# Self-attention in a decoder layer: VectorE's normalised input and low part placed ahead of mixing and gates, gates and weight splitting placed in other head steps

## The chip, the core and the metric

The kernel runs on one core of one Trainium2 chip, as one program for all its engines: TensorE (PE), VectorE (DVE), ScalarE (ACT), GpSimd (POOL) and the queue that issues transfers (SP). The metric is device microseconds (us) from launch to end, the median of several runs. Less is better.

## What is computed

One decoder layer on `x` of 16 sequences x 256 tokens x 128 features: a self-attention with three branches, a cross-attention to 64 context tokens, and a mixture of 8 experts of which each token takes two. Each of the three adds its result to `x`. The change touches only the self-attention stage, whose core is this:

```python
def _layernorm(x, axis=-1, eps=1e-05):
    m = jnp.mean(x, axis=axis, keepdims=True)
    v = jnp.var(x, axis=axis, keepdims=True)
    return (x - m) / jnp.sqrt(v + eps)
...
    q = (h @ w_qc @ w_qup).reshape(b, t, H, D).transpose(0, 2, 1, 3)
    q = _rmsnorm(_apply_partial_rope(q, cos, sin), g_qnorm)
    k = _rmsnorm(_apply_partial_rope(h @ w_k, cos, sin), g_knorm)
    v = h @ w_v
...
    g = jax.nn.sigmoid(q @ w_gate + b_gate)
    g = g / jnp.clip(g.sum(-1, keepdims=True), 1e-06)
    mixed = g[..., 0:1] * comp_out + g[..., 1:2] * sel_out + g[..., 2:3] * sw_out
...
x = x + _L0_attn_ref(_layernorm(x, axis=-1), ...)
```

Here `h` is the normalised input, `H` = 8 heads and `D` = 64. `comp_out` attends to the means of 8 blocks of 32 tokens, `sel_out` to chosen blocks and `sw_out` to a window of 64 tokens; the gates `g` mix the three.

## The kernel before

The stage works on one sequence (called a batch, `b`) at a time, with all its 256 tokens on chip. Its main loop runs 8 times and handles two batches in each pass (`par` 0, then 1). A batch is cut into eight head steps, `h` = 0 to 7. Each engine has a program of its own that goes through the same head steps, and each executes its program strictly in the written order; between engines there are semaphore waits. So the order of the calls in `tensor`, `vector`, `scalar` and `gpsimd` is the schedule, written out by hand. There is no planner.

In the head steps of batch `b` three batches are in work at once: the attention of `b` and of `b + 1` (scores, exponentials, values), the front of `b + 1` (normalised and transposed queries and keys, gates' inputs), and the early part of `b + 2`. The early part is what the change is about. It runs through four engines:

- VectorE, `dve_early(..., "hn")`: the normalised input `a_hn` = (x - mean) * rstd, two instructions (line 1305); it needs `a_rstd` from GpSimd.
- TensorE, `pe_early(..., "hT")` in head step 4: two transposes of `a_hn` into the PSUM bank X (line 1418). Ahead of them in TensorE's program stand, in the same head step, the value projection of `b + 1` (line 1459), the values (line 1656) and the row sums (line 1668); the first of these waits until VectorE has made all four mixing products.
- ScalarE, `act_early(..., "hT")` in head step 4: the copy of X rounded to 16 bits, `a_hThi` (line 1500). Ahead of it in ScalarE's program stands `act_tail(b + 1, par, 0)`, the exponential `a_ea` of `a_dx` (line 1733), which waits for VectorE's `a_dx`.
- VectorE, `dve_early(..., "hTlo")`: the low part, `a_hTlo` = X - `a_hThi` (line 1310).
- TensorE, `pe_early(..., "q")` in head step 5: six matmuls with 512 columns that project the queries from `a_hThi` and `a_hTlo` (line 1424). In its program they stand behind the scores (lines 1578, 1579) and the transposed scores called keys (lines 1629 to 1637) of that head step.

The other pieces of VectorE's program that the change moves or moves past:

- `dve_tail(..., 3)`, the mixing: four products `a_mixm` (line 1718) that each wait for a pair of matmuls (line 1773) in PSUM, and one addition (line 1721).
- `dve_gates`: ten instructions (lines 1398 to 1407) that make the gates `a_gate` and the block probabilities `a_pcs`. They are read in head steps 0 and 1 of the next batch.
- `dve_tail(b + 1, par, 0)`: three lines (1690 to 1693) that make `a_dx`.
- `dve_max`: the row maxima of one head's scores (lines 1589 to 1592); two heads in each of head steps 1, 2, 5 and 6. TensorE may not overwrite a score bank before them. Behind the last two comes `dve_shift` (lines 1600 to 1605, ending in `a_nm`), for which TensorE's transposes in head steps 3 and 7 (line 1613) wait.
- `split_expert(..., 1)`, once in a pass, at `par` 0: the low part of an expert's first weight, `W1lo` (line 2344). SP loads the next expert's weight only after it, and after the last load it starts filling a table in HBM (line 2328).

The order in VectorE's program around the change, in head steps 3 to 5 and 7:

```python
                    if h == 3:
                        self.dve_tail(dve, b, 1 - par, 3)
                        self.dve_early(dve, st, b + 2, "hn")
                        self.dve_front(dve, None, b + 1, 1 - par, "kc")
                    if h == 4:
                        self.dve_gates(dve, b, par)
                        self.dve_tail(dve, b + 1, par, 0)
                    if h == 5:
                        self.dve_early(dve, st, b + 2, "hTlo")
                        if par == 0:
                            self.k.split_expert(dve, i, 1)
```

The two maxima of head step 5 are issued at the start of that step, so ahead of `"hTlo"`.

Of the kernel before, what the change touches and what calls it, by code (L numbers as in the profile page):

```python
# [313 lines left out]
class Experts:  # L314
# [135 lines left out]
    def vector(self, dve):  # L450
        st = Steps(dve, self.step)
        e = []
        dve.wait_ge(self.k.router.pos_ready.sem, self.k.router.rounds + 1)
        for t in range(-2, self.NT):
            if t >= 0 and t % 8 == 0:
                e += self.values(mybir.EngineType.DVE, self.k.router.tabE, t)
            self.dve_low(dve, t + 2)
            if t >= 0:
                self.dve_rows(dve, st, t, e[t])
        self.combine(dve, st)  # L460
# [654 lines left out]
class SelfAttention:  # L1115
# [764 lines left out]
    def vector(self, dve):  # L1880
        st = Steps(dve, self.early_step)
        rope, qn = Steps(dve, self.rope_step), Steps(dve, self.qn_step)
        self.ms_steps = Steps(dve, self.ms_step)
        self.kc_steps, self.cg_steps = Steps(dve, self.kc_step), Steps(dve, self.cg_step)
        self.gate_steps, self.dx_steps = Steps(dve, self.gate_step), Steps(dve, self.dx_step)
        self.shift_steps, self.tail_steps = Steps(dve, self.shift_step), Steps(dve, self.tail_step)
        for what in ("stats", "hn", "hTlo"):
            self.dve_early(dve, st, 0, what)
        self.clear_probs(dve)
        for what in ("ms_q", "ms_k"):  # L1890
            self.dve_early(dve, st, 0, what)
        self.k.vector_later(dve)
        self.dve_front(dve, rope, 0, 0, "rope")
        self.dve_front(dve, qn, 0, 0, "qn")
        self.dve_front(dve, None, 0, 0, "QSlo")
        self.k.clear_later(dve)
        for what in ("kc", "vc", "cg"):
            self.dve_front(dve, None, 0, 0, what)
        for h in range(4):
            self.dve_max(dve, 0, h)  # L1900
        self.dve_early(dve, st, 1, "stats")
        self.dve_shift(dve, 0, 0, 0)
        self.dve_shifted(dve, 0, 0)
        for what in ("hn", "hTlo", "ms_q", "ms_k"):
            self.dve_early(dve, st, 1, what)
        self.dve_front(dve, rope, 1, 1, "rope")
        self.dve_tail(dve, 0, 1, 0)
        dve.wait_ge(self.k.x_loaded[1], 16)
        dve.wait_ge(self.k.consts_ready, 3)
        dve.wait_ge(self.k.cleared, 3)  # L1910
        with dve.Fori(0, self.k.B // 2) as i:
            for par in range(2):
                b = i * 2 + par
                for h in range(self.H):
                    u, j = h // 4, h % 4
                    nb, npar, nu = (b, par, 1) if u == 0 else (b + 1, 1 - par, 0)
                    if j == 3:
                        self.dve_shifted(dve, nb, nu)
                    for x in ((), (0, 1), (2, 3), ())[j]:
                        self.dve_max(dve, nb, 4 * nu + x)  # L1920
                    if j == 2:
                        self.dve_shift(dve, nb, npar, nu)
                    if h == 0:
                        self.dve_front(dve, qn, b + 1, 1 - par, "qn")
                        self.dve_early(dve, st, b + 2, "stats")
                        if par == 0:
                            self.k.split_expert(dve, i, 0)
                        self.dve_front(dve, None, b + 1, 1 - par, "QSlo")
                    if h == 1:
                        self.dve_tail(dve, b, 1 - par, 2)  # L1930
                    if h == 3:
                        self.dve_tail(dve, b, 1 - par, 3)
                        self.dve_early(dve, st, b + 2, "hn")
                        self.dve_front(dve, None, b + 1, 1 - par, "kc")
                    if h == 4:
                        self.dve_gates(dve, b, par)
                        self.dve_tail(dve, b + 1, par, 0)
                    if h == 5:
                        self.dve_early(dve, st, b + 2, "hTlo")
                        if par == 0:  # L1940
                            self.k.split_expert(dve, i, 1)
                    if h == 7:
                        self.dve_early(dve, st, b + 2, "ms_q")
                        self.dve_early(dve, st, b + 2, "ms_k")
                        self.dve_front(dve, rope, b + 2, par, "rope")
                        self.dve_tail(dve, b, 1 - par, 6)
                        self.dve_front(dve, None, b + 1, 1 - par, "vc")
                        self.dve_front(dve, None, b + 1, 1 - par, "cg")
        for j in (2, 3, 6):
            self.dve_tail(dve, self.k.B, 1, j)  # L1950

# [582 lines left out]
```

## Time and profile before

| | us |
|---|---|
| median of 3 runs | 1446.78 |
| fastest and slowest of them | 1429.13 and 1453.4 |
| profiled execution, its own time | 1446.46 |
| its span, first to last instruction | 1444.7 |
| the stage's main loop within it | from about 65 to 718 |

The profiled execution is timed at 1446.46 us, of which 1.8 us lie around the span. All durations below come from it. The times within the trace count from the start of the span. "Granted clock" is the share of TensorE's full clock that the chip allowed in a stretch: 1.00 is 2.4 GHz and 0.50 is 1.2 GHz, and values between are a mixture of the two over the stretch. "Idle before" is the time in which the engine stood ahead of an instruction, with the instruction that ended the wait. Over the whole span the mean granted clock was 0.874.

The rows have these columns. Waits: engine and line that waited, what it waited for, us in total, times, longest us. Timeline: start and duration in us, engine, line, operation, output and inputs with shapes, count (a row with x2 spans two instructions), idle time before. Windows: the stretch and its length in us, then busy us and instructions of TensorE (in the last group of that view also of its weight loads, VectorE, ScalarE and GpSimd), the granted clock, the share and GB/s of the transfers.

### The profile page before, as it was taken

The numbers are of one execution on the slowest core, as the hardware profiler recorded it, in microseconds if no ns is written. First come the engines' busy times: TensorE is split into PE (matmuls) and PEld (weight loads), VectorE is DVE, ScalarE is ACT, GpSimd is POOL, SyncE is SP. The second block draws the span as 40 slices with busy tenths as digits, with TensorE's granted clock in tenths as the row PEclk, the third lists the DMA queues.
The fourth block names the chain that finished last, engine by engine and source line by source line (L and its number), as shares of the span: only waits on it lengthen the run. The fifth ranks groups of instructions, "written<-read, shape, count | busy, mean of one in ns | idle before, by whom it ended". The sixth has DMA issues, their size and how long they took to land.

```text
span 1444.7 us, 37192 instructions
## 1 busy us (share of the span) xinstructions
PE 1161.6 (80%) x13562; PEld 794.8 (55%) x13651; DVE 944.5 (65%) x3517; ACT 576.7 (40%) x1305; POOL 319.8 (22%) x422
## 2 busy tenths in 40 slices
PE   2699888989888898969868888888888888469992
PEld 1366556655555565646545555555555555258882
DVE  4677677767667677747746777767777677523334
ACT  1244343433344343424314554454544445145551
POOL 6221011111111011111210003212032120435552
PEclk9999899888889899979958998789987899589996
DMA  4000000000000000999000000000000000022225
GB/s 103 1 9 2 9 1 3 9 2 9 2 9 2 10 1 3 201 179 174 3 4 2 2 2 15 7 8 15 0 15 6 9 15 0 21 58 68 70 73 182
DMA packets 61205, 47.04 MB, mean 33 GB/s; under 512 B 6318, under 2 KB 55377, under 8 KB 60577
## 3 DMA queue, kind: packets, MB, share of 16 engines
q1 hardware_dynamic: 56496, 36.71, 12.7%
q0 software_dynamic: 4592, 8.60, 1.9%
q8 instruction: 95, 1.56, 0.5%
q14 instruction: 22, 0.17, 0.0%
HBM read 17.57 MB, written 28.64 MB: 32 GB/s over the span
## 4 chain that ended last, share of the span: by engine, by line
PE 54%; DVE 26%; issue 10%; DMA 4%; ACT 2%; POOL 2%; SPq 1%; DVEq 0%; POOLq 0%; ACTq 0%
PE ps L1656 4%; DVE x_mneg L778 4%; PE ps L768 4%; PE ps L1579 3%; PE ps L686 3%; PE ps L1424 3%; DMA f_xs<-sorted_rows 3%; PE ps L380 3%; PE ps L1785 3%; PE ps L849 3%; PE ps L1632 2%; PE ps L1634 2%; PE ps L818 2%; PE ps L1637 2%; PE ps L1578 2%
## 5 line engine op out<-in xcount | busy, mean ns | idle before, releaser
L838 ACT ACTIVATE x_E<-ps 128x512 f32<-128x512 f32 x256 | 153.4, 609 | 72.1 <-PE ps L818 70.0
L777 DVE TENSOR_REDUCE x_mneg<-ps 128x1 f32<-128x192 f32 x262 | 92.5, 353 | 103.7 <-PE ps L762 102.3
L768 PE MATMUL ps<-x_QM,x_KT 32*128 32x256 f16 (+2 forms) x771 | 108.7, 251 | 26.9 <-DVE x_QM L803 14.5
L778 DVE TENSOR_REDUCE x_mneg<-ps 128x1 f32<-128x320 f32 x262 | 125.9, 481 | 0.0
L1555 POOL TENSOR_TENSOR a_rope<-a_qraw,rope_sb 128x144 f32<-128x144 f32 x36 | 18.0, 500 | 486.6 <-ACT a_sq L1511 486.6
L768 PE MATMUL ps<-x_KT,x_QT 24*128 24x192 f16 (+1 forms) x524 | 111.2, 295 | 0.8 <-issue 0.8
L1675 ACT COPY a_OT<-ps 128x448 f32<-128x448 f32 x65 | 34.6, 532 | 192.0 <-PE ps L1656 192.0
L1645 ACT ACTIVATE a_E<-ps 128x512 f32<-128x512 f32 x128 | 77.0, 601 | 73.4 <-PE ps L1637 73.3
L478 POOL DMA_INDIRECT expert_rows<-f_ost,f_idu x78 | 76.8, 984 | 78.4 <-DVE f_ost L447 62.3
L768 PEld LDWEIGHTS ps<-x_QM,x_KT 32*128 32x128 f16 x771 | 54.7, 96 | 68.2 <-issue 31.6
L1589 DVE TENSOR_REDUCE a_mneg<-ps 128x2 f32<-128x256 f32 x132 | 55.3, 419 | 56.0 <-PE ps L1579 55.8
L1579 PE MATMUL ps<-a_KT,a_QT 128*64 128x128 f16 (+3 forms) x660 | 86.8, 243 | 2.2 <-issue 0.6
L1656 PE MATMUL ps<-a_E,a_V 128*64 128x64 f32 (+2 forms) x1300 | 85.3, 287 | 0.0
L1632 PE MATMUL ps<-a_mT,select 32*128 32x256 f16 (+2 forms) x387 | 53.3, 247 | 36.9 <-issue 28.3
L849 PE MATMUL ps<-x_E,x_V 128*10 128x256 f32 (+2 forms) x1560 | 80.4, 346 | 0.0
L818 PE MATMUL ps<-maskk_x,identB 128*128 128x64 bf16 (+1 forms) x771 | 78.6, 215 | 0.0
L762 PE MATMUL ps<-maskq_x,identB 128*128 128x128 bf16 x524 | 77.9, 234 | 0.0
L1656 PEld LDWEIGHTS ps<-a_E,a_V 128*64 128x64 f32 x1300 | 71.3, 157 | 11.3 <-issue 2.0
L380 PE MATMUL ps<-W2f,f_h 128*128 x624 | 75.9, 275 | 0.0
L1579 PEld LDWEIGHTS ps<-a_KT,a_QT 128*128 128x128 f16 (+1 forms) x660 | 44.5, 105 | 55.0 <-issue 44.3
L380 PEld LDWEIGHTS ps<-W2f,f_h 128*128 128x128 f32 x624 | 72.7, 192 | 0.4
L444 DVE TENSOR_TENSOR f_o<-ps,b_all 128x256 f32<-128x256 f32 x39 | 16.6, 425 | 81.4 <-PE ps L380 81.4
(363 smaller groups left out, 2932.0 us busy)
## 6 DMA issues: line engine op xcount, KB each, us to landing
sorted_rows<-pad_row SPq DMA_DIRECT2D x8, 2080.0 KB, 32.4
f_xs<-sorted_rows SPq DMA_DIRECT2D x39, 130.0 KB, 2.2
f_y<-expert_rows SPq DMA_DIRECT2D x4, 1024.0 KB, 8.1
ffn_raw<-in_L_ffn_W_dram SPq DMA_DIRECT2D x8, 256.0 KB, 2.6
out_dram<-f_y SPq DMA_DIRECT2D x8, 256.0 KB, 5.3
expert_rows<-f_ost,f_idu POOLq DMA_INDIRECT x78
sorted_rows<-r_rows,r_posu POOLq DMA_INDIRECT x64, 2.3
ctx_all<-in_ctx_dram SPq DMA_DIRECT2D x1, 512.0 KB, 6.5
```

The costliest lines, as they stand in the source:

```text
L380: last = pe.matmul(k.ps[:, 6 + g, s * P:(s + 1) * P], self.h32[:, g, c, s * P:(s + 1) * P], w2, start=(c == 0 and s == 0), stop=(c == self ...
L762: last = pe.matmul(self.s_bank(h)[:, at:at + P], self.k.identB[:, :], self.k.maskq_x[:, :], start=False, stop=True, skip_group_check=True)
L768: pe.matmul(out, weights, moving, start=start, stop=False, skip_group_check=True)
L777: dve.tensor_reduce(m[:, 0:1], S[:, 0:192], AX.X, ALU.max, negate=True)
L778: dve.tensor_reduce(m[:, 1:2], S[:, 192:512], AX.X, ALU.max, negate=True)\
L818: last = pe.matmul(self.t_bank(h)[:, at:at + n], self.k.identB[:, :], self.k.maskk_x[:, m:m + n], start=False, stop=True, skip_group_check ...
L838: act.activation(self.E32[:, u % 2, h % 4, :], self.t_bank(h), ACT.Exp).then_inc(self.exp_done.sem, 1)
L849: last = pe.matmul(self.o_bank(half)[32 * j:32 * j + self.VW, (u % 2) * 256 + q0:(u % 2 + 1) * 256], self.V32[:, par, c, 4 * u + j, :], se ...
L1579: mm = lambda out, q, keys, stop=False: pe.matmul(out, Q[:, q], K[:, keys], start=False, stop=stop)
L1632: pe.matmul(T[:, at:at + n], k.select[:, 2 * h + wo, :], mT[:, q0:q0 + n], start=False, stop=False)
L1645: act.activation(self.E32[:, h, :], self.t_bank(h), ACT.Exp).then_inc(self.exp_done.sem, 1)
L1656: last = pe.matmul(self.O[D * j:D * j + D, w * 256 + q0:w * 256 + q0 + n], self.V32[:, par, o, :], self.E32[:, 2 * p + j, at:at + n], star ...
```

## The change

Only the order of VectorE's program in the main loop is changed; the programs of the other engines are the same, row for row, and nothing is computed differently.

```diff
                     if h == 3:
+                        self.dve_early(dve, st, b + 2, "hn")
                         self.dve_tail(dve, b, 1 - par, 3)
-                        self.dve_early(dve, st, b + 2, "hn")
                         self.dve_front(dve, None, b + 1, 1 - par, "kc")
                     if h == 4:
+                        self.dve_tail(dve, b + 1, par, 0)
+                        self.dve_early(dve, st, b + 2, "hTlo")
+                    if h == 5:
                         self.dve_gates(dve, b, par)
-                        self.dve_tail(dve, b + 1, par, 0)
-                    if h == 5:
-                        self.dve_early(dve, st, b + 2, "hTlo")
-                        if par == 0:
-                            self.k.split_expert(dve, i, 1)
                     if h == 7:
...
                         self.dve_front(dve, None, b + 1, 1 - par, "vc")
                         self.dve_front(dve, None, b + 1, 1 - par, "cg")
+                        if par == 0:
+                            self.k.split_expert(dve, i, 1)
```

First place: VectorE, head step 3, between the copy of the transposed shifts (`a_mT`) and the mixing products (`a_mixm`); the difference of the two programs. `REGISTER_ALU` and `ISA` rows prepare a wait or an address.

```order
 L1619 COPY a_mT<-ps 32x256
+L1303 REGISTER_ALU
+L1305 TENSOR_SCALAR a_hn<-x_all,a_mv,a_rstd 128x128 x2
 L1717 ISA
 L1718 TENSOR_TENSOR a_mixm<-a_OT,ps 128x512
```

The normalisation `a_hn` stood behind the addition of line 1721 and now stands ahead of the first product.

Second place: VectorE, from head step 4 to the first maxima of head step 5 (`a_mneg`). Before, the last two rows of the gates are followed by `a_n` and `a_dx`, and then by the maxima:

```order
L1406 TENSOR_TENSOR a_gcl<-a_gate,a_cl 128x16
L1407 TENSOR_TENSOR a_pcs<-a_EX,a_gcl 128x128
L1690 TENSOR_TENSOR a_n<-a_nm 128x16
L1691 TENSOR_TENSOR a_n<-a_nm 128x16
L1693 TENSOR_TENSOR a_dx<-a_n,a_nm 128x32 x2
L1587 ISA
L1589 TENSOR_REDUCE a_mneg<-ps 128x2
L1591 TENSOR_REDUCE a_mneg<-ps 128x1
```

Now, from the last row of the block means (`a_kcg`) on:

```order
L1363 SCALAR_TENSOR_TENSOR a_kcg<-a_kc,a_kcg 128x8
L1690 TENSOR_TENSOR a_n<-a_nm 128x16
L1691 TENSOR_TENSOR a_n<-a_nm 128x16
L1693 TENSOR_TENSOR a_dx<-a_n,a_nm 128x32 x2
L1310 TENSOR_TENSOR a_hTlo<-ps,a_hThi 128x256
L1587 ISA
L1589 TENSOR_REDUCE a_mneg<-ps 128x2
L1591 TENSOR_REDUCE a_mneg<-ps 128x1
```

The ten gate instructions moved from ahead of `a_dx` to behind the two heads' maxima of head step 5, and `a_hTlo` moved from behind these maxima to directly behind `a_dx`.

Third place: VectorE at `par` 0, the end of head step 7 and the start of the next batch (`a_qn`, the normalised queries); the difference of the two programs.

```order
 L1387 TENSOR_TENSOR a_EX<-a_czr,a_cm 128x16x8
 L1389 TENSOR_TENSOR a_EX<-sink,a_cm 128x16
+L2343 REGISTER_ALU
+L2344 REGISTER_ALU
+L2344 SCALAR_TENSOR_TENSOR W1lo<-ffn_raw,W1hi 128x512
 L1341 TENSOR_TENSOR a_qn<-a_qraw,a_rq 128x18x32
 L1343 TENSOR_TENSOR a_qn<-a_rope,a_rq 128x18x32
```

`W1lo` stood behind `a_hTlo` in head step 5 and now stands between the end of one batch and the first work of the next.

## Rows read from the trace of the kernel before

**Rows 1.** The waits of PE in the main loop, 65 to 718 us.
```profile
PE ps L1424 <- DVE a_hTlo L1310: 34.6, 16, 2.6
PE ps L1632 <- issue: 28.3, 9, 8.8
```

**Rows 2.** The timeline of all engines, head steps 4 and 5, one batch.
```profile
289.26 0.43 PE L1418 MATMUL ps<-identF,a_hn 128*128 128x128 f32 x2
...
289.67 0.30 DVE L1398 TENSOR_REDUCE a_cl<-a_EX 128x16 f32<-128x144 f32 x1
...
291.73 0.39 PE L1637 MATMUL ps<-a_QT,a_KT 128*128 128x128 f16 x5
...
292.24 0.17 DVE L1690 TENSOR_TENSOR a_n<-a_nm 128x16 f32<-128x16 f32 x1
...
292.54 0.29 DVE L1693 TENSOR_TENSOR a_dx<-a_n,a_nm 128x32 f32<-128x32 f32 x2
...
292.86 0.26 ACT L1733 ACTIVATE a_ea<-a_dx 128x64 f32<-128x64 f32 x1 [3.74 <-DVE a_dx L1693]
293.03 0.35 ACT L1500 CAST a_hThi<-ps 128x256 f16<-128x256 f32 x1
...
294.20 0.42 DVE L1310 TENSOR_TENSOR a_hTlo<-ps,a_hThi 128x256 f16<-128x256 f32 x1
...
294.68 0.39 PE L1424 MATMUL ps<-WQ_hi,a_hThi 128*128 128x512 f16 x1 [2.56 <-DVE a_hTlo L1310]
```

**Rows 3.** PE and granted clock from L1424 to L1474, all 16 batches.
```profile
97.45:107.48 10.03, 9.88 (x102) 1.00 0.11 26
133.07:143.10 10.03, 9.88 (x102) 1.00 0.01 2
...
255.06:269.09 14.03, 13.88 (x101) 0.67 0.05 19
294.68:306.28 11.60, 11.45 (x101) 0.85 0.01 1
...
sum 189.78, PE 187.40; mean PE 11.71
```

**Rows 4.** The timeline of DVE, head step 3, the same batch.
```profile
282.94 0.28 DVE L1619 COPY a_mT<-ps 32x256 f16<-32x256 f16 x1 [0.38 <-PE ps L1613]
283.75 1.29 DVE L1718 TENSOR_TENSOR a_mixm<-a_OT,ps 128x512 f32<-128x512 f32 x2 [0.53 <-PE ps L1773]
...
287.96 0.60 DVE L1305 TENSOR_SCALAR a_hn<-x_all,a_mv,a_rstd 128x128 f32 x2
```

**Rows 5.** The timeline of DVE and PE, first batch at full clock, head step 6.
```profile
99.62 0.42 DVE L1589 TENSOR_REDUCE a_mneg<-ps 128x2 f32<-128x256 f32 x1 [1.63 <-PE ps L1579]
...
101.92 0.24 DVE L1605 TENSOR_TENSOR a_nm<-a_mst 128x8 f32<-128x8 f16 x2
...
103.25 0.28 PE L1613 MATMUL ps<-ident,a_mst 128*32 128x128 f16 x2
```

**Rows 6.** The timeline of DVE and PE, the split and the next batch's start.
```profile
254.91 0.68 DVE L2344 SCALAR_TENSOR_TENSOR W1lo<-ffn_raw,W1hi 128x512 f32 x1
...
275.86 0.69 DVE L1353 TENSOR_TENSOR a_QS<-a_qn,a_QS 128x512 f16<-128x512 f32 x1
...
277.36 1.06 PE L1444 MATMUL ps<-ident,a_QS 128*128 128x128 f16 x16
...
282.62 0.28 PE L1613 MATMUL ps<-ident,a_mst 128*32 128x128 f16 x2 [0.19 <-DVE a_nm L1605]
283.34 0.59 PE L1773 MATMUL ps<-a_cT,spread 32*128 32x256 f16 x4 [0.44 <-ACT a_cT L1739]
```

**Rows 7.** PE and granted clock, two batches, keys of step 4 to L1424.
```profile
124.32:131.86 7.54, 7.48 (x109) 5.46 (x110) 7.09 (x26) 1.37 (x5) 0.00 (x0) 0.78 0.01 2
285.93:292.12 6.19, 6.13 (x109) 4.24 (x110) 5.81 (x19) 0.77 (x2) 0.00 (x0) 1.00 0.01 3
```

**Rows 8.** The timeline of PE, the wait that follows the first of these.
```profile
133.07 0.39 PE L1424 MATMUL ps<-WQ_hi,a_hThi 128*128 128x512 f16 x1 [1.21 <-DVE a_hTlo L1310]
```

## The prediction, made before the changed kernel was run

> **What bounds the kernel now.** I read the waits first, then the timeline around the longest one, then the granted clock around it. In the main loop TensorE's largest wait is for `a_hTlo`: 34.6 us in 16 waits, one in every batch, none over 2.6 us [rows 1]. The second, 28.3 us, is put down to "issue" ahead of line 1632; it falls at the loop's jump back, has nothing to do with VectorE, and I leave it as it is.
>
> The timeline shows why `a_hTlo` is late [rows 2]. TensorE transposed `a_hn` by 289.69 (289.26 + 0.43), so the input of `a_hThi` was there. But ScalarE made `a_hThi` only at 293.03, directly behind `a_ea`, and `a_ea` had waited 3.74 us for `a_dx`. VectorE had spent 289.67 to 292.24 on the ten gate instructions and made `a_dx` only then. After that it took two heads' maxima before `a_hTlo` at 294.20. TensorE was through with its keys at 292.12 (291.73 + 0.39) and stood until 294.68, that is 2.56 us. The reader is to see that neither VectorE's nor ScalarE's total load makes this wait: it is the place of `a_dx` and of `a_hTlo` in VectorE's program.
>
> The third view is the clock. From the query projection (line 1424) to the transposes of line 1474 TensorE does the same work in each batch. At clock 1.00 this leg takes 10.03 us; behind a wait of 2.56 us it took 14.03 us at 0.67 and 11.60 us at 0.85 [rows 3]. So TensorE does not only stand; after standing it runs at 1.2 GHz for part of the leg. The 16 legs sum to 189.78 us, against 16 x 10.03 = 160.48 us, so the low clock behind these waits costs 29.3 us.
>
> **The change, part by part.**
>
> *`a_dx` and `a_hTlo` ahead of gates and maxima.* I move the instructions of [rows 2]. `a_hn` leaves the stretch ahead of `a_ks`, so the block means end some 0.5 us earlier: 289.67 becomes about 289.2 (0.60 for two instructions, less the overlap of about 0.1 with the neighbours). `a_n` and `a_dx` take 0.59 us (292.24 to 292.83) and end at 289.8. ScalarE then runs `a_ea` at once and `a_hThi` 0.17 us behind its start, as in the rows: 289.97 to 290.32, and the transposes of 289.69 are done by then. VectorE stands some 0.6 us, and `a_hTlo` ends near 290.8. TensorE arrives at 292.12. The wait of 2.56 us is gone with about 1.3 us to spare. I therefore count the whole 34.6 us, and with the wait its cause for the low clock in the leg: 29.3 us. Together 63.9 us.
>
> *What stands behind the new wait.* VectorE now waits for `a_hThi` at the head of its queue, with the maxima of head step 5, the gates, the maxima of step 6 and the shift behind it. The maxima start at 290.8 instead of 292.75 and end near 292.3. The scores that they free are overwritten in head step 6, behind the six projections, at 292.12 + 1.3 or later, so nothing waits.
>
> *The gates in head step 5.* 2.57 us, now 292.3 to 294.9. Here VectorE used to stand. In the batch at full clock the maxima of step 6 started 2.17 us after the projection's start (99.62 - 97.45), `a_nm` was done at 102.16 and TensorE took the shift at 103.25 [rows 3, 5], a cover of 1.09 us. With the projection at 292.12 the maxima could start at 294.3 and start at 294.9: 0.6 us late, within the cover. Cost nothing; if the cover were gone, 0.6 us in each of 16 batches, 10 us.
>
> *`a_hn` ahead of the mixing.* Two instructions, 0.60 us. VectorE stood 0.53 us ahead of the first product, behind the copy of `a_mT` [rows 4], so some 0.05 us are left over: 16 x 0.05 = 0.8 us, if all of that reaches TensorE. If `a_hn` hid nothing it would be 16 x 0.60 = 9.6 us.
>
> *`W1lo` at the batch boundary.* 0.68 us in 8 batches, now ahead of `a_qn`. It delays the low queries, done at 276.55 (275.86 + 0.69) where TensorE wants them at 277.36: cover 0.81 us [rows 6]. Farther on VectorE runs without a gap into `a_nm`, for which TensorE stood 0.19 us; but behind that it stood 0.44 us for ScalarE [rows 6], which takes up most of the delay, and `a_hn` and the first product come later by the same. Bounds 0 and 8 x 0.68 = 5.4 us; I take 0, since the wait for ScalarE is the nearest row. SP's queue: the next weight is wanted a whole pass later, and the table fill starts later by the rest of one batch, with no wait behind it in this loop.
>
> *A clock that falls elsewhere.* The low level also occurs without this wait. In one batch it came in head step 4: 7.54 us for a stretch that took 6.19 us at 1.00, so 1.35 us [rows 7]. That batch's wait for `a_hTlo` was 1.21 us instead of 2.56, just 1.35 less [rows 8]: the wait hid it. Two more of the 16 waits were short in this way. My sum keeps these three. Without the waits such a fall is no longer hidden. Bounds: none in 16 batches (3 x 1.35 = 4 us better) and all 16 (13 x 1.35 = 17.6 us worse). The nearest row says that it is seldom; I take two more, 2.7 us. At the seven jumps the low level may be shorter or longer by half the difference of two legs, (14.03 - 11.60) / 2 = 1.2 us [rows 3], 8.5 us either way; I take 0.
>
> The sum against the profiled execution: 1446.46 - 34.6 - 29.3 + 0.8 + 2.7 = 1386.1, rounded to 1386 us. That execution lies 0.3 us under the median of its kernel's runs, which spread from 1429 to 1453, so about 17 below and 7 above.
>
> **The rivals.**
>
> *The wait goes, the low clock stays, in whole or by half.* The chip grants the low level in other places instead. For it speaks that one batch had the low level in head step 4, with no such wait ahead [rows 7]; against it, that the leg behind the short wait of 1.21 us ran at 1.00 [rows 3, 8]. If all of it stays: 1446.5 - 34.6 + 0.8 = 1413 us. If half of the 29.3 us stays: 1413 - 14.6 = 1398 us. A rule of the Trainium skill leans to this side: "TensorE: Matmul & The Clock Gate", section "What's actually happening", has it that for modelling, the clock's ramp is worth under 1% of a typical kernel's span. By that page an estimate of what can come back is at most 14.5 us, and of the time 1446.5 - 34.6 - 14.5 + 0.8 = 1398 us. The trace does not bear the rule out: the 29.3 us of these legs alone are 2.0% of the time [rows 3].
>
> *The wait moves to the shift.* `a_hThi` comes later than reckoned, VectorE stands longer, and gates and maxima push `a_nm` past the cover of 1.09 us [rows 5]. If all 2.57 us of the gates less that cover were to show, 1.5 us x 16 = 24 us: 1386 + 24 = 1410 us. Against it speaks the spare 1.3 us ahead of it.
>
> *The change does not do what it says.* `a_hThi` would be held by something that `a_dx` only hides. Then 1446 us. Against it: the transposes ended 3.3 us ahead of `a_hThi` and ScalarE had nothing but `a_ea` in between [rows 2].
>
> *Slower: the clock does not come back.* TensorE was busy for 13.88 of 14.03 us in one leg and still had 0.67 [rows 3], so being busy does not bring the full level at once. One us at 1.2 GHz costs about 0.43 us: 4.00 us in that leg, of which (1 - 0.67) x 2 x 14.03 = 9.3 us were low. The change gives 63.9 / 16 = 4.0 us a batch; it is eaten up when a batch without the wait has 9.3 us at the low level that my sum does not have, in the leg or in head steps 0 to 4. At 13 us it is 5.6 us a batch, 1446.5 + 16 x 1.6 = 1472 us. Against it: the two legs at 97 and 133 us held 1.00 throughout [rows 3], and theirs are waits under 1.3 us, the nearest thing here to no wait.
>
> **How the numbers follow.** My forecast 0.74; the wait goes and the low clock stays 0.07 in whole and 0.05 by half; the wait moves 0.07; no effect 0.04; slower 0.03. The forecast's own range is 1375 (no fall in head step 4, 6.7 us, and shorter ones at half the jumps, 4.2 us) to 1410 (all 16 fall, 15 us, and 8.5 us at the jumps). With the rivals at 1410 and 1413, and part of the spread of the runs on both sides, the range is 1368 to 1416. A difference under about 2%, 29 us here, can hardly be told from no change; faster by more means under 1417.5. The forecast and most of the first two rivals lie there: 0.91. Within 2%: the no-effect case, half of the slower one and what the first two may lose on top: 0.07. Slower by over 2%: 0.02.
>
> **What would show it.** In the profile after: TensorE's wait for `a_hTlo` in the loop near 0; `a_hThi` within 1 us of its transposes; the legs from line 1424 to line 1474 at 10.03 us and clock 1.00; VectorE standing some 0.6 us ahead of `a_hTlo`, and little ahead of the maxima of step 6; the wait for `a_nm` in head step 7 still none; the wait for `a_nm` in head step 3 longer where `W1lo` was, and the one for ScalarE behind it shorter. I am wrong if TensorE waits as long at another line, if the legs stay over 11.5 us though the wait is gone, or if the low clock in head step 4 occurs in most batches.

## The result, and the profile after

| | us |
|---|---|
| changed kernel, median of 10 runs | 1383.08 (1375.83 to 1388.78) |
| kernel before, median of 10 runs beside it | 1445.63 (1429.13 to 1458.81) |
| ratio, 95% interval | 0.9594, 0.9554 to 0.9635 |
| profiled execution of the changed kernel | 1386.96, span 1385.2, mean granted clock 0.889 |

The forecast was 1386 us with a range of 1368 to 1416. The profiled spans differ by 1444.7 - 1385.2 = 59.5 us, where the sum had 60.4. Ratios, here and below, are formed from executions in the fast state alone, so they are not everywhere the quotient of the medians.

First the waits of TensorE in the main loop, in the same view as [rows 1], over 65 to 718 us (the loop now ends at about 660, so rows of the next stage stand in it too; they and the smaller ones are left out):

```profile
PE ps L1632 <- issue: 27.4, 12, 6.7
PE ps L1773 <- ACT a_cT L1739: 6.9, 16, 0.8
PE ps L1613 <- DVE a_nm L1605: 4.6, 12, 1.0
...
```

The row for `a_hTlo`, 34.6 us in 16 waits, is gone, and no new row has taken its place. The "issue" ahead of line 1632 is still there, 27.4 for 28.3 us. Next the timeline of the place that [rows 2] showed:

```profile
383.26 0.17 DVE L1363 SCALAR_TENSOR_TENSOR a_kcg<-a_kc,a_kcg 128x8 f16<-128x8 f32 x1
...
383.44 0.43 PE L1418 MATMUL ps<-identF,a_hn 128*128 128x128 f32 x2
383.63 0.29 DVE L1693 TENSOR_TENSOR a_dx<-a_n,a_nm 128x32 f32<-128x32 f32 x2
...
383.96 0.26 ACT L1733 ACTIVATE a_ea<-a_dx 128x64 f32<-128x64 f32 x1 [0.65 <-DVE a_dx L1693]
...
384.12 0.35 ACT L1500 CAST a_hThi<-ps 128x256 f16<-128x256 f32 x1
...
384.51 0.42 DVE L1310 TENSOR_TENSOR a_hTlo<-ps,a_hThi 128x256 f16<-128x256 f32 x1 [0.58 <-ACT a_hThi L1500]
...
385.92 0.39 PE L1637 MATMUL ps<-a_QT,a_KT 128*128 128x128 f16 x5
386.14 0.38 PE L1424 MATMUL ps<-WQ_hi,a_hThi 128*128 128x512 f16 x1
...
386.31 0.29 DVE L1398 TENSOR_REDUCE a_cl<-a_EX 128x16 f32<-128x144 f32 x1
```

ScalarE waits 0.65 us for `a_dx` instead of 3.74. `a_hThi` starts 0.25 us behind the end of its transposes (383.87), VectorE stands 0.58 us for it, `a_hTlo` ends at 384.93 and TensorE comes for it at 386.14, so 1.2 us are to spare. The gates start at 386.31, beside the projection. Then the legs of [rows 3], all 16 of them, of which three rows stand here:

```profile
97.07:107.09 10.02, 9.87 (x106) 1.00 0.00 0
...
274.90:284.92 10.02, 9.87 (x105) 1.00 0.01 2
...
566.18:576.20 10.02, 9.87 (x105) 1.00 1.23 177
...
sum 160.35, PE 157.99; mean PE 9.87
```

Each of these legs, which run from the projection to the transposes of line 1474, is at 10.02 or 10.03 us and clock 1.00: 160.35 us in place of 189.78, so 29.4 us came back. The places of [rows 5] and [rows 6], where the moved gates and `W1lo` might have shown, read so:

```profile
241.54 0.29 DVE L1407 TENSOR_TENSOR a_pcs<-a_EX,a_gcl 128x128 f32<-128x128 f32 x1
241.96 0.42 DVE L1589 TENSOR_REDUCE a_mneg<-ps 128x2 f32<-128x256 f32 x1
...
244.25 0.24 DVE L1605 TENSOR_TENSOR a_nm<-a_mst 128x8 f32<-128x8 f16 x2
...
244.93 0.28 PE L1613 MATMUL ps<-ident,a_mst 128*32 128x128 f16 x2
...
262.87 0.28 PE L1613 MATMUL ps<-ident,a_mst 128*32 128x128 f16 x2 [0.37 <-DVE a_nm L1605]
263.41 0.59 PE L1773 MATMUL ps<-a_cT,spread 32*128 32x256 f16 x4 [0.25 <-ACT a_cT L1739]
```

VectorE goes from the gates (`a_pcs`) into the maxima of head step 6 without standing, `a_nm` ends at 244.49 and TensorE takes the shift at 244.93: 0.44 us are left of the cover. In head step 3 behind `W1lo` TensorE stands 0.37 + 0.25 = 0.62 us, against 0.19 + 0.44 = 0.63 before.

What is left over is called the rest of a batch, from the end of a leg to the end of the keys ahead of the next projection (or to the projection, where that starts first). In the seven passes with the loop's jump back it sums to 206.71 us, 207.39 before. In the eight without the jump it reads thus (same columns), of before:

```profile
107.48:131.86 24.38, 23.24 (x329) 0.93 0.01 2
187.14:210.17 23.03, 21.89 (x329) 1.00 0.01 2
...
sum 186.94, PE 177.86; mean PE 22.23
```

and of after:

```profile
177.91:200.77 22.86, 21.73 (x329) 1.00 0.05 14
249.16:274.90 25.74, 24.39 (x329) 0.87 0.04 12
323.62:347.83 24.21, 23.04 (x329) 0.93 0.04 13
...
sum 191.43, PE 181.90; mean PE 22.74
```

The undisturbed rest, at clock 1.00, is 0.17 us shorter, 22.86 for 23.03. The timeline above shows where from: the projection starts at 386.14, 0.17 us ahead of the end of the last keys (385.92 + 0.39 = 386.31), an overlap that it did not have while it waited. But the low clock of [rows 7] now comes in four of the eight (two at 24.2 us, two at 25.7), where it came in two; such a place is called a fall below. So from the projection at 63.6 us to the end of the last leg the ledger of what was gained is: waits 34.65, legs 29.43, rest without the jump -4.49, with it +0.68, together 60.3 us. The whole span lost 59.5, so some 0.8 us were lost outside of this stretch.

### The profile page after: what moved, and what is told of

Read it like the earlier page. It is cut to its first block, busy times and chain, and to the rows that moved or that the text cites. A ratio compares the mean times of both kernels' runs of the same rounds, so it can differ in the third digit from the quotient of the medians.

```text
span 1385.2 us, 37192 instructions
## 1 busy us (share of the span) xinstructions
PE 1138.5 (82%) x13562; PEld 792.2 (57%) x13651; DVE 941.9 (68%) x3517; ACT 576.6 (42%) x1305; POOL 322.8 (23%) x422
## 4 chain that ended last, share of the span: by engine, by line
PE 63%; DVE 19%; issue 8%; DMA 4%; ACT 3%; POOL 2%; SPq 1%; DVEq 0%; POOLq 0%; ACTq 0%
PE ps L1656 6%; PE ps L1579 5%; DVE x_mneg L778 4%; PE ps L768 4%; PE ps L1632 3%; PE ps L686 3%; PE ps L1634 3%; PE ps L380 3%; PE ps L849 3%; DMA f_xs<-sorted_rows 3%; PE ps L1668 3%; PE ps L1785 3%; PE ps L1637 2%; PE ps L818 2%; PE ps L1424 2%
## 5 line engine op out<-in xcount | busy, mean ns | idle before, releaser
L1675 ACT COPY a_OT<-ps 128x448 f32<-128x448 f32 x65 | 34.6, 532 | 179.9 <-PE ps L1656 179.9
L1579 PE MATMUL ps<-a_KT,a_QT 128*64 128x128 f16 (+3 forms) x660 | 82.2, 234 | 2.0 <-issue 0.3
L1632 PE MATMUL ps<-a_mT,select 32*128 32x256 f16 (+2 forms) x387 | 53.5, 248 | 35.2 <-issue 27.4
L309 POOL DMA_INDIRECT sorted_rows<-r_rows,r_posu x64 | 62.9, 983 | 20.9 <-issue 20.9
```

The costliest lines, as they stand in the source:

```text
L1579: mm = lambda out, q, keys, stop=False: pe.matmul(out, Q[:, q], K[:, keys], start=False, stop=stop)
L1632: pe.matmul(T[:, at:at + n], k.select[:, 2 * h + wo, :], mT[:, q0:q0 + n], start=False, stop=False)
```

## The experiments

Each was run beside the kernel before on the same chip. The runs of before spread over some 3% (1415.8 to 1463.2 us in all).

| label | what it is | median, range (us) | ratio, 95% interval |
|---|---|---|---|
| e1_hn_only | before, `hn` ahead of mixing | 1427.63, 1421.66 to 1432.39 | 0.9936, 0.9891 to 0.9981 |
| e2_dx_only | before, `a_dx` ahead of gates | 1437.53, 1432.3 to 1448.27 | 1.0046, 1.0003 to 1.0089 |
| e3_htlo_only | before, `hTlo` ahead of maxima | 1408.38, 1406.87 to 1413.82 | 0.9846, 0.9747 to 0.9946 |
| e4_busy_wait | before, wait filled | 1421.54, 1417.14 to 1429.95 | 0.9924, 0.9878 to 0.997 |
| e5_gates_between | changed, gates ahead of maxima | 1393.59, 1381.77 to 1397.34 | 0.9696, 0.9632 to 0.9761 |
| e6_split_step6 | changed, `W1lo` in head step 6 | 1382.87, 1377.9 to 1386.33 | 0.9611, 0.9561 to 0.9661 |
| e7_busy_step3 | e6, wait of head step 3 filled | 1379.47, 1373.38 to 1386.08 | 0.9587, 0.9534 to 0.964 |
| e8_after_again | changed, beside e5 to e7 | 1378.99, 1376.3 to 1386.18 | 0.9601, 0.9549 to 0.9654 |
| e9_two_moves | changed, `hn` and `W1lo` put back | 1401.69, 1390.21 to 1412.28 | 0.9806, 0.9749 to 0.9863 |
| e10_hn_back | changed, `hn` alone put back | 1374.57, 1371.88 to 1383.87 | 0.9661, 0.961 to 0.9713 |
| e11_split_step5 | changed, `W1lo` alone put back | 1378.59, 1375.81 to 1383.57 | 0.9677, 0.9632 to 0.9722 |
| e12_after_third | changed, beside e10 and e11 | 1377.35, 1373.72 to 1379.46 | 0.9664, 0.962 to 0.9708 |

### One part of the change at a time

**e1_hn_only**

```diff
                     if h == 3:
+                        self.dve_early(dve, st, b + 2, "hn")
                         self.dve_tail(dve, b, 1 - par, 3)
-                        self.dve_early(dve, st, b + 2, "hn")
```

> Before, with only a_hn moved ahead of the mixing. Theory (one serial chain on VectorE from the mixing to a_hTlo sets the wait): the chain is shorter by about 0.5 us, so the wait for a_hTlo falls from 2.56 to about 2.05 us in a batch, 8 us less over 16; a_hTlo is still behind gates and maxima. If the low clock follows the wait's length, some legs come back to full clock and the time is 1425 to 1438 us; if not, 1438. Rival (a_hn is what TensorE's transposes, and so everything, waits for): the wait goes nearly to 0 and the time comes near 1383.

**e2_dx_only**

```diff
                     if h == 4:
+                        self.dve_tail(dve, b + 1, par, 0)
                         self.dve_gates(dve, b, par)
-                        self.dve_tail(dve, b + 1, par, 0)
```

> Before, with only a_dx (and so ScalarE's a_ea and a_hThi) ahead of the gates; a_hTlo stays behind the maxima. Theory (VectorE's own order keeps a_hTlo late): a_hThi is made by about 290.9 instead of 293.4 us in the batch shown, yet a_hTlo does not move, the wait stays at 2.56 us and the time at 1446 us. Rival (a_dx alone held the chain): the wait goes and the time falls by over 30 us.

**e3_htlo_only**

```diff
                         self.dve_tail(dve, b + 1, par, 0)
-                    if h == 5:
                         self.dve_early(dve, st, b + 2, "hTlo")
+                    if h == 5:
```

> Before, with only a_hTlo ahead of the two heads' maxima, behind gates and a_dx. Theory: VectorE now stands about 0.5 us for a_hThi, a_hTlo ends about 0.75 us earlier, the wait falls from 2.56 to about 1.8 us, 10 to 12 us less over 16 batches, and up to 29 us more if the clock does not fall behind a wait of that length: 1405 to 1436 us. Rival (the maxima were all that held it): the wait goes nearly to 0 and the time comes to about 1383.

The waits of TensorE for `a_hTlo` in the loop, first of e1:

```profile
PE ps L1424 <- DVE a_hTlo L1310: 30.8, 16, 2.0
```

then of e2:

```profile
PE ps L1424 <- DVE a_hTlo L1310: 33.3, 16, 2.7
```

Moving `hn` takes 0.5 us off each wait. Moving `a_dx` alone takes off nothing: the gates still stand ahead of `a_hTlo`, and it ends no earlier although `a_hThi` does. Moving `hTlo` alone, in e3, leaves waits of 1.77 us where the clock is full ahead of them. So the mixing, the block means, the gates, `a_dx`, the maxima and `a_hTlo` are one serial chain in VectorE's program. None of the three does what the whole does: the best of them, e3, stands at 0.9846.

The legs of these kernels say more on the clock. In e1 every leg behind a wait of 1.99 to 2.05 us takes 11.4 to 11.6 us, and the one behind a wait of 0.21 us takes 10.03. In e3 a wait of one length is followed by the full clock or by a leg with the low level in part of it; two windows of e3, each behind a wait of 1.77 or 1.78 us:

```profile
96.18:107.75 11.57, 11.57 (x103) 0.86 0.07 23
132.56:142.59 10.03, 10.03 (x103) 1.00 0.01 2
```

### The same wait, but TensorE busy in it

**e4_busy_wait** leaves VectorE's program as before and puts ten matmuls of 512 columns, which nobody reads, into TensorE's program ahead of the projection. They fill the wait.

```diff
                     if h == 5:
+                        for _ in range(10):
+                            pe.matmul(self.Y, self.k.WQ_hi[:, 0:P], self.k.WQ_lo[:, :], start=True, stop=True)
                         self.pe_early(pe, b + 2, "q")
```

> Before, with ten matmuls of 512 columns ahead of the query projection whose result nobody reads (they write a PSUM bank that the projection overwrites), so that TensorE works for about 2.2 of the 2.56 us in which it stood. The order of VectorE is that of before, so the projection starts as late as before. Theory (the low clock in the leg behind is caused by TensorE standing): the legs from line 1424 to line 1474 come back to 10.0 us at clock 1.00, 29 us less, minus about 1 us in the passes where the wait was only 1.2 us: 1415 to 1422 us. Rival (the low clock belongs to this part of the program, or is granted elsewhere instead): the legs keep 11.6 to 14 us and the time stays at 1446 or a little more.

The remaining wait, and the legs of e4 (columns as in [rows 3]):

```profile
PE ps L1424 <- DVE a_hTlo L1310: 2.8, 7, 0.4
```

```profile
97.48:107.50 10.02, 10.02 (x103) 1.00 0.10 26
133.09:143.12 10.03, 10.03 (x103) 1.00 0.01 2
...
250.86:260.88 10.02, 10.02 (x103) 1.00 0.10 26
...
sum 160.38, PE 160.38; mean PE 10.02
```

In seven batches the projection still waits for `a_hTlo`, by 0.4 us at most, and in the others the added matmuls end last; so it starts no earlier than its inputs allow, and what differs is what TensorE does until then. And all 16 legs run at 1.00 and sum to 160.38 us, the sum of the changed kernel. That separates the two terms of the sum: the low clock in the legs is a consequence of TensorE standing, and its 29 us in these two executions are a gain of their own beside the wait. The span is 26.3 us shorter, less than the legs gave back. Where no fall comes, the added matmuls cost nothing, as they stand in place of the wait: the rest is 25.19 us, where it was 23.03 and a wait of 2.56. Where the clock falls in head step 4, the rest is up to 27.9 us, where the fall had been hidden in a shorter wait (24.38 + 1.21 = 25.59). The ratio, 0.9924, says still less, 0.3 to 1.2% of the time. So 29 us is the figure of the profiled executions and not of every one; in the profile of e2, where TensorE waits for `a_hTlo` as before, the legs sum to 183.9 us, 23 over 160.5.

### Where the gates may stand

**e5_gates_between** is the changed kernel with the gates still in head step 4, behind `a_hTlo` but ahead of the maxima of head step 5.

```diff
                         self.dve_early(dve, st, b + 2, "hTlo")
-                    if h == 5:
                         self.dve_gates(dve, b, par)
```

> The changed kernel, with the gates back ahead of the maxima of head step 5 (a_dx, a_hTlo, gates, maxima). Theory: the wait for a_hTlo stays gone, but the maxima start about 2.6 us later, and the scores of head step 6, which overwrite the banks that these maxima read, now wait for them: about 1 us in a batch ahead of line 1578 or 1579, 10 to 20 us over 16 batches, more where the clock falls behind it: 1393 to 1415 us. Rival (where the gates stand does not matter once a_hTlo is early): 1383 us.

A timeline of e5 at the scores of head step 6, and the leg of that batch:

```profile
129.03 0.29 DVE L1407 TENSOR_TENSOR a_pcs<-a_EX,a_gcl 128x128 f32<-128x128 f32 x1
129.46 0.42 DVE L1589 TENSOR_REDUCE a_mneg<-ps 128x2 f32<-128x256 f32 x1
...
129.93 0.35 DVE L1592 TENSOR_REDUCE a_mneg<-ps 128x1 f32<-128x192 f32 x1
...
130.34 0.39 PE L1578 MATMUL ps<-maskq_a,identB 128*128 128x512 bf16 x1 [0.80 <-DVE a_mneg L1592]
```

```profile
128.08:139.13 11.05, 10.10 (x105) 1.00 0.01 1
```

Nothing in the loop waits for `a_hTlo`, but the first head's maxima now end at 130.28, behind the gates, and TensorE stands 0.80 us for the score bank that they free. The leg is 11.05 us at full clock; the 16 sum to 176.64 us, 16 more than in the changed kernel. So the wait can move, to a third place that my rivals did not name, and placing the gates behind the maxima is worth 16 us in the legs. What it is worth in the whole time is less sure: the median is 14.6 us above e8, but the intervals of the two ratios just overlap, and the profiled spans are 1380.0 and 1377.1 us, as no fall stands in e5's rests without the jump (shown further down).

### What `hn` and `W1lo` are for

**e9_two_moves** keeps the early `a_dx` and `a_hTlo` and the late gates, and leaves `hn` behind the mixing and `W1lo` in head step 5, behind the gates.

```diff
                     if h == 4:
-                        self.dve_gates(dve, b, par)
                         self.dve_tail(dve, b + 1, par, 0)
-                    if h == 5:
                         self.dve_early(dve, st, b + 2, "hTlo")
+                    if h == 5:
+                        self.dve_gates(dve, b, par)
                         if par == 0:
```

> Before, with only the two moves that the theory needs: a_dx and a_hTlo directly behind the block means, the gates behind the maxima of head step 5. a_hn stays behind the mixing, and W1lo stays in head step 5, behind the gates. Theory: a_hTlo comes 0.5 us later than in the changed kernel, at about 291.3 us in the batch shown, still ahead of TensorE at 292.1, so the wait is gone and the time is that of the changed kernel, 1376 to 1389 us; the normalised input ahead of the mixing adds nothing to it. Rival (a_hn ahead of the mixing is needed too): a wait of up to 0.5 us stays in every batch, and the time is 8 us or more above, 1391 us or more.

Both the theory (the time of the changed kernel) and its rival (a wait for `a_hTlo` that stays) missed: the wait for `a_hTlo` is gone here too, but the time is well above the changed kernel's. The interval of its ratio begins at 0.9749, above the ends of those of all three measurements of the changed kernel (0.9708 at most). The timeline of one of the passes that lost, and that batch's leg:

```profile
170.65 0.69 DVE L2344 SCALAR_TENSOR_TENSOR W1lo<-ffn_raw,W1hi 128x512 f32 x1 [0.21 <-DVE a_pcs L1407]
171.26 0.42 DVE L1589 TENSOR_REDUCE a_mneg<-ps 128x2 f32<-128x256 f32 x1
...
173.16 0.49 POOL L1555 TENSOR_TENSOR a_rope<-a_qraw,rope_sb 128x144 f32<-128x144 f32 x1 [26.32 <-ACT a_sq L1511]
173.28 0.46 DVE L1603 TENSOR_TENSOR a_mst<-a_mcl,a_mst 128x16 f16<-128x16 f32 x1
...
173.61 0.49 POOL L1556 TENSOR_TENSOR a_rope<-a_qraw,rope_sb 128x144 f32<-128x144 f32 x1
...
173.77 0.43 DVE L1605 TENSOR_TENSOR a_nm<-a_mst 128x8 f32<-128x8 f16 x2
...
174.25 0.29 PE L1613 MATMUL ps<-ident,a_mst 128*32 128x128 f16 x2 [1.16 <-DVE a_nm L1605]
```

```profile
167.23:180.04 12.81, 11.65 (x107) 0.87 0.06 20
```

This is what the rival at the shift feared, in three passes. The projection started at 167.23, so the maxima of head step 6 start 4.03 us behind it, where they start 2.83 us behind it in the changed kernel (241.96 - 239.13): about 0.5 us of that are `hn`, 0.7 us `W1lo`, by their own durations (0.60 and 0.69 us). `a_nm` then ends 1.6 us later than in the changed kernel, of which 0.4 us are new: `a_mst` and the two instructions of `a_nm` took 0.46 and 0.43 us beside GpSimd's `a_rope`, and 0.23 and 0.24 in every pass in which they ended ahead of it. The cover of 0.44 us is overrun, TensorE stands 1.16 us, and the clock falls behind it. The same three things stand at 322.87 and 473.93 us, and those are the only three legs over 10.2 us (12.80 to 13.00). In the other five passes with `W1lo` VectorE was some 0.7 us earlier against TensorE (in one, 247.53 - 244.20 = 3.33 us to the maxima), and the cover held. The three legs account for 9.4 us (169.8 for 160.35 in sum). The ratio lies 1.4 to 2.1% above the changed kernel's, 20 to 30 us; the profiled execution, 1394.58 us, is one of the faster ones of e9, and where the slower ones lose the rest is not shown.

**e10_hn_back** puts back only `hn`, and **e11_split_step5** only `W1lo`; **e12_after_third** is the changed kernel beside them.

```diff
                     if h == 3:
-                        self.dve_early(dve, st, b + 2, "hn")
                         self.dve_tail(dve, b, 1 - par, 3)
+                        self.dve_early(dve, st, b + 2, "hn")
```

> The changed kernel with a_hn back behind the mixing, W1lo at the batch boundary. The run of the two moves alone stood up to 1.16 us at the shift of head step 7 for a_nm in the passes with par 0, though not for a_hTlo. Theory (a_hn and W1lo ahead of the maxima of step 6 add up to more than the cover at that shift, which is about 0.45 us in the changed kernel): a_hn alone makes a_nm about 0.5 us later, a wait of about 0.1 us in most batches, 0 to 3 us in all: 1379 to 1390 us. Rival (a_hn alone was the cause): a wait of 0.5 us or more in every batch, and the time is near 1395.

```diff
                     if h == 5:
                         self.dve_gates(dve, b, par)
+                        if par == 0:
+                            self.k.split_expert(dve, i, 1)
...
-                        if par == 0:
-                            self.k.split_expert(dve, i, 1)
```

> The changed kernel with W1lo in head step 5, behind the gates, and a_hn ahead of the mixing. Theory: W1lo with the wait that it brings (0.2 us for the gates' last instruction) makes a_nm 0.9 to 1.1 us later in eight batches, against a cover of about 0.45 us: a wait of 0.4 to 0.7 us at the shift of head step 7 with par 0, none with par 1, 3 to 6 us, more where the clock falls behind it: 1382 to 1395 us. Rival (only both together matter): no wait, 1383 us.

> The changed kernel once more, on the chip of the two runs above it: 1376 to 1389 us, with no wait for a_nm at the shift of head step 7.

Neither alone costs anything that these runs can tell: 1374.57 and 1378.59 us beside 1377.35, with intervals that overlap nearly whole. In e10 the shift comes some 0.14 us later and the legs are up to 10.17 us; in e11 the shift at `par` 0 comes 0.13 to 0.32 us later and the legs there are 10.14 to 10.34, where 0.4 to 0.7 us of waiting were expected. Either is at the end of the cover or a little past it, at full clock; together they are far enough past it that the clock falls. So `hn` and `W1lo` are worth nothing that these runs can tell singly and 1.4 to 2.1% as a pair (0.9806 beside 0.9594 to 0.9664), once the gates stand where they stand.

### The low clock in head step 4

**e6_split_step6** moves `W1lo` from the batch boundary to behind the shift of head step 6. **e7_busy_step3** adds to that two matmuls of 512 columns, read by nobody, ahead of the wait for `a_cT` in head step 3.

```diff
+                    if h == 6 and par == 0:
+                        self.k.split_expert(dve, i, 1)
                     if h == 7:
...
-                        if par == 0:
-                            self.k.split_expert(dve, i, 1)
```

> The changed kernel, with W1lo issued behind the shift of head step 6 instead of at the batch boundary. Theory (W1lo at the boundary makes the shift of head step 3 late by about 0.2 us in eight batches, from 0.19 to 0.37 us of waiting, and VectorE stands 0.8 to 1.4 us in head step 6): the wait for a_nm goes back to 0.19 us there, 0 to 2 us less in all, and with luck fewer falls of the clock in head step 4: 1375 to 1383 us. Rival (W1lo costs nothing where it is): 1383 us.

```diff
                         pe.wait_ge(self.Q_ready[1].sem, self.Q_ready[1].value(b + 1, 1))
+                        for _ in range(2):
+                            pe.matmul(self.Y, self.k.WQ_hi[:, 0:P], self.k.WQ_lo[:, :], start=True, stop=True)
                         self.pe_tail(pe, b, 1 - par, 3)
```

> The kernel of e6 with two matmuls of 512 columns, read by nobody, in head step 3 of TensorE, in the wait for ScalarE's a_cT (line 1773). Theory (the falls of the clock in head step 4, seven in the profile of the changed kernel at 1.4 to 2.9 us each, come from TensorE standing in head step 3): fewer falls, up to 13 us less, against 0 to 0.2 us of work too much in each of 16 batches, 0 to 3 us more: 1368 to 1383 us. Rival (the falls come from what TensorE does there, not from its standing): the falls stay and the time is that of e6 or up to 3 us more.

> The changed kernel once more, on the chip of the two runs above it, to compare them with: 1376 to 1389 us.

The waits of head step 3 in e6, at the place that 262.87 and 263.41 us showed above:

```profile
119.52 0.29 PE L1613 MATMUL ps<-ident,a_mst 128*32 128x128 f16 x2 [0.19 <-DVE a_nm L1605]
120.24 0.59 PE L1773 MATMUL ps<-a_cT,spread 32*128 32x256 f16 x4 [0.43 <-ACT a_cT L1739]
```

It is 0.62 us again, only divided otherwise, and the undisturbed rest is 22.86 us in both kernels, so `W1lo` costs TensorE nothing at either place. Two of the eight rests without the jump had a fall in e6. These rests in e7:

```profile
177.96:201.04 23.08, 22.28 (x331) 1.00 0.01 2
...
sum 185.17, PE 178.60; mean PE 22.33
```

Seven of the eight are 23.07 or 23.08 us at 1.00, that is 22.86 and 0.2 of added matmuls; the eighth is 23.62. In the changed kernel three or four of these eight had a fall in each of its three profiles. So with TensorE busy in head step 3 no fall stands in these rests, as the theory has it. But that the standing there makes the falls is not shown, since e5 stands as long at that place and has none either. Its waits in one batch, then its rests without the jump:

```profile
191.26 0.28 PE L1613 MATMUL ps<-ident,a_mst 128*32 128x128 f16 x2 [0.38 <-DVE a_nm L1605]
191.79 0.59 PE L1773 MATMUL ps<-a_cT,spread 32*128 32x256 f16 x4 [0.24 <-ACT a_cT L1739]
```

```profile
177.54:200.40 22.86, 21.73 (x329) 1.00 0.04 14
...
sum 182.89, PE 173.83; mean PE 21.73
```

All eight are at 22.86 or 22.87 us and 1.00. So the wait of 0.62 us may be needed for a fall but does not bring one by itself; what else must come together is open. Nor did the time follow in e7: 1379.47 beside 1378.99 us of e8. The added matmuls cost 0.2 us in every batch, and the passes with the jump hardly changed (without the last, which scatters most, 169.2 us in e7 and 170.3 in the first profile of the changed kernel). No version tried is shown to beat the changed kernel.

## Why the prediction was right, and where it missed

- *The bound.* The wait for `a_hTlo` was the place of two instructions in VectorE's program, not a load. Right: with the same instructions in another order it is gone, and the spare time was 1.2 us where I had 1.3.
- *The wait, 34.6 us.* Right: 34.65 in the ledger. No single move gives it (e1 to e3).
- *The low clock in the legs, 29.3 us.* Right for this execution, 29.4, and shown to hang on the standing itself (e4). That settles the rival in which the low clock stays. The rule of the Trainium skill that I had set beside it ("TensorE: Matmul & The Clock Gate", section "What's actually happening": the ramp is worth under 1% of a typical kernel's span) is not borne out here: 29.4 us are 2.0% of the time, and e4 and the changed kernel both got them back.
- *What stands behind the new wait, and the gates.* I had 0.49 us left of the cover at the shift (1.09 - 0.6); 0.44 were left. Right, but I took the order of gates and maxima as given and priced only the shift: e5 shows that the score bank of head step 6 would have cost 16 us in the legs had the gates come first.
- *`a_hn`, +0.8 us.* Not seen: the undisturbed rest is 0.17 us shorter, not 0.05 longer. It is not `hn` that shortens it, since e9 has 22.86 too without `hn` moved and e1 has 23.03 with it. The 0.17 us are the overlap of projection and keys that comes back with the wait gone (386.31 - 386.14); without it the rest is as long as before.
- *`W1lo`, nothing.* Right at its place, 0.62 us for 0.63. But I had priced `hn` and `W1lo` only as costs, and missed that as a pair they hold the gates within the cover (e9).
- *The clock that falls elsewhere, two more falls of 1.35 us.* This step was mis-sized. With the three that were there I had five in 16 batches, each of the size of [rows 7]. There are seven in this profile: four in the rests without the jump, and three in passes with it, at 306, 524 and 603 us. Of the four, two have the size that I took (1.35 and 1.40 us) and two cost 2.9 us (25.74 - 22.86), a size that I had not seen. The four cost 8.5 us, the two of before 2.7; that is 5.8 us more in these rests alone, against my 2.7 for all. What starts a fall is open (e5, e7).
- *The jumps, taken as 0.* They came out at +0.7 us by two things that cancel: six passes longer by 2.9 us together, in which two of the falls lie, and the last, beside the table fill, shorter by 3.6 (36.44 for 40.01). The last is no effect of the change that can be told: it took 33.8 us in e2 and 39.2 in e6.

So the two large terms, 64 us, came out as the sum had them. That it also came within 0.9 us of the span's change is luck: the falls cost more than I took, and the overlap, `a_hn` and the jumps gave most of that back. The three profiles of the changed kernel lie 13 us apart.

## What to carry to other kernels

Where engines run hand-written programs, look for the wait's cause in the order of the engine that ends it: here what the waiting engine wanted stood behind ten instructions that nobody wanted yet. When TensorE stands once in each pass, compare the legs behind long and short waits at the granted clock, as the standing can cost nearly as much again as the wait (29.4 us beside 34.6 here). Before moving work into a gap, list every reader behind it with its spare time, since two moves that cost nothing one by one can be past the cover together.

## What was not expected of the hardware

- A wait's length alone did not decide the clock behind it. Behind 1.77 us the leg was at the full clock or had 1.2 GHz in part of it (e3); behind 1.21 us for `a_hTlo` it was full [rows 3, 8], behind 1.16 us at the shift of e9 the leg went to 0.87.
- Small VectorE instructions, `a_mst` and the two of `a_nm`, took 0.46 and 0.43 us beside GpSimd's `a_rope`, 0.23 and 0.24 elsewhere, in three of three passes where they met (e9). The Trainium skill, "SBUF — State Buffer", section "Who interferes with whom", says that a VectorE instruction with two inputs in SBUF contends with a GpSimd instruction that reads SBUF, and the one that comes later waits. The trace agrees with that, as the two rows started 0.12 and 0.16 us behind an `a_rope`; the port itself was not tested.
- The changed kernel's runs spread over 0.9% (1375.83 to 1388.78), those of before over 2% beside them (1429.13 to 1458.81). Its three profiles have spans of 1385.2, 1377.1 and 1371.9 us with the same order of work, so single spans say nothing here below 1%.
